# Moving normalizations from VectorE to ScalarE and weight remainders from VectorE to GpSimd, in a three-stage kernel

### What does this kernel compute?

```python
x = x + tanh(g_xattn) * cross_attention(layernorm(x), ctx, ctx, ...)      # 16 heads
X = layernorm(x)
nx = rmsnorm(X, g1)                                # input of the self attention, 4 heads
X = X + self_attention(nx) @ Wo.T
nx = rmsnorm(X, g2)                                # input of router and experts
logits = nx @ Wr.T + expert_bias
topw, topi = top_k(softmax(logits), 2); topw = softmax(topw)
moe = swiglu(nx, shared) + sum_over_2(topw * swiglu(nx, expert[topi]))
x = x + tanh(g_ffn) * (X + moe)
```

### What was edited?

Six things are moved. The normalization ahead of the self attention goes from VectorE to ScalarE, which scales the rows `xf` that GpSimd made, in place of the loaded rows. The second normalization (`normalize_moe`) goes from VectorE to ScalarE. The weight remainders (`w_low`) go from VectorE, four pieces of 384 columns, to GpSimd, one piece of 1,536. The logits are taken up at the start of the following body, and the routing's steps are put in another order and at other units, the rank matmuls at unit 4 in place of unit 1. The copy of the token rows (`copy_rows`) comes one body later. In the late part, the split of x for batch b + 2 is done where that of b + 1 was begun before, and the transfers and routing steps have a new order.

```diff
-STATS_AT, NORM1_AT = 6, 7
+STATS_AT, NORM1_AT = 4, 7
...
-    TASKS = {(0, "B"): ["V"], (0, "C"): ["X0"], (1, "A"): ["N"], (1, "B"): ["X1"], (1, "C"): ["W0"], (2, "B"): ["W1"],
-             (3, "C"): ["Q0"], (4, "C"): ["K"], (5, "C"): ["Q1"], (6, "B"): ["Y0"],
+    TASKS = {(0, "B"): ["V"], (0, "C"): ["X0"], (1, "B"): ["X1"], (1, "C"): ["W0"], (2, "B"): ["W1"],
+             (3, "C"): ["Q0"], (4, "A"): ["N"], (4, "C"): ["K"], (5, "C"): ["Q1"], (6, "B"): ["Y0"],
...
-    ROUTE_AT = {(0, "turned"): [0, 1], (0, "divided"): [2, 3, 4], (1, "turned"): [5, 6], (1, "divided"): [7, 8],
-                (2, "max"): [9, 10], (2, "turned"): [11, 12], (3, "max"): [13, 14], (3, "turned"): [15]}
+    ROUTE_AT = {(0, "divided"): [0, 1], (2, "divided"): [2, 3, 4], (3, "divided"): [5, 6, 7], (4, "max"): [8, 9],
+                (4, "turned"): [10, 11], (4, "divided"): [12], (5, "divided"): [13, 14, 15]}
...
     def load_x(sp, b):
-        past(sp, xn_ready, QT * b)
         past(sp, xf_ready, QT * b)
+        past(sp, xn_ready, b)
...
+            if lo < -1:
+                route["copy_rows"](sp, b - 2, xn2, (xn2_ready, b - 1))
+            if hi == 1:
+                experts["const_loads"](sp)
...
             if lo < 0:
-                route["copy_rows"](sp, b - 1, xn2, (xn2_ready, b))
                 store_base(b - 1)
...
-            chain(pool.tensor_tensor(both, r2, rstd, ALU.mult))
             past(pool, xf_stored, 16 * b)
+            past(pool, xn_ready, b)
...
             if lo < 0:
                 rms(b - 1)
+                experts["w_low"](pool, b - 1, 0, bear_wait)
             if lo < -1:
                 route["scatter"](pool, b - 2)
...
+        def normalize(b):                                   # ScalarE
+            past(act, xT_turned, 2 * b)
+            act.wait_ge(xf_ready, QT * b + QT)
+            for t in range(QT):
+                ins = act.mul(xn[:, t, :], xf[:, t, :], r_small[:, 4, t:t + 1])
+            ins.then_inc(xn_ready, 1)
+
+        def normalize_moe(b):
+            act.wait_ge(rms_step, 2 * b + 2)
+            past(act, moe_turned, 2 * b)
+            past(act, route["rows_copied"], 32 * b)
+            for t in range(QT):
+                ins = act.mul(xn2[:, t, :], x2[:, t, :], rms2[:, 1, t:t + 1])
+            ins.then_inc(xn2_ready, 1)
...
-                if u in (0, 2) and lo < -1:
-                    route["exponentials"](act, b - 2, u // 2)
                 if u in (2, 3) and lo < 0:
                     square_sums(b - 1, u - 2)
-                if u in (3, 4, 5, 6) and lo < 0:
-                    experts["w_high"](act, b - 1, 0, u - 3)
+                if u in (1, 3) and lo < -1:
+                    route["exponentials"](act, b - 2, u // 2)
+                if u in (1, 2, 4, 6) and lo < 0:
+                    experts["w_high"](act, b - 1, 0, (1, 2, 4, 6).index(u))
+                if u == 5 and lo < 0:
+                    normalize_moe(b - 1)
+                if u == 6 and hi >= 2:
+                    normalize(b + 2)
...
-        def normalize(b):                                   # VectorE
-            dve.wait_ge(r_step, 7 * b + 7)
-            past(dve, xT_turned, 2 * b)
-            for t in range(QT):
-                dve.tensor_scalar(xn[:, t, :], xt[:, t, :], mv[:, t, 0:1], r_small[:, 5, t:t + 1],
-                                  ALU.subtract, ALU.mult).then_inc(xn_ready, 1)
...
                 if live(u, 2, lo, hi):
                     maxima(b, u)
+                if u == 0 and lo < -1:
+                    dve.wait_ge(logits_done, b - 1)
+                    route["take_logits"](dve, b - 2, ps_m)
...
-                if u == 5 and lo < 0:
-                    normalize_moe(b - 1)
-                if u == 6 and hi >= 2:
-                    normalize(b + 2)
                 if u == 7 and lo < 0:
                     make_base(b - 1)
-                    dve.wait_ge(logits_done, b)
-                    route["take_logits"](dve, b - 1, ps_m)
-                if u in (3, 4, 5, 6) and lo < 0:
-                    experts["w_low"](dve, b - 1, 0, u - 3)
...
         load_x(sp, 2)
+        route["copy_rows"](sp, B - 2, late["xn2"], (late["xn2_ready"], B - 1))
...
         load_base(2, 5)
+        load_x(sp, 4)
         route["copy_rows"](sp, B - 1, late["xn2"], (late["xn2_ready"], B))
-        load_x(sp, 4)
...
-    def w_low(dve, e, k, i):
-        dve.wait_ge(hi_ready, PIECES * e + i + 1)
...
+    def w_low(pool, e, k, bear_wait):
+        pool.wait_ge(hi_ready, PIECES * e + PIECES)
+        bear_wait(11 if not isinstance(e, int) or e < B - 1 else e + 13 - B)
+        at = bass.ds(e * W_ALL, W_ALL)
+        pool.tensor_tensor(w_lo[:, at], stage[:, k, :], w_hi[:, at].bitcast(F32), ALU.subtract).then_inc(lo_ready, 1)
...
             for b in range(3, B):                           # late part, ScalarE
                 ex["silu"](act, b, 0)
                 ex["hd_high"](act, b, 0)
-                if b == 3:
-                    route["exponentials"](act, B - 1, 1)
-                if b + 1 < B:
-                    ex["xd_high"](act, b + 1)
                 ex["silu"](act, b, 1)
+                if b + 2 < B:
+                    ex["xd_high"](act, b + 2)
                 ex["hd_high"](act, b, 1)
-                if b in (4, 5):
+                if b in (3, 4):
                     for i in range(4):
-                        ex["w_high"](act, b + 3, (1, 0)[b - 4], i)
+                        ex["w_high"](act, b + 4, (1, 0)[b - 3], i)
```

More of the change, by code:

```diff
@@ L750, in self_stage @@
     mv = own("mv", [P, QT, 2])
-    r_small = own("r_small", [P, 6, QT])
+    r_small = own("r_small", [P, 5, QT])
     neg_max = own("neg_max", [P, 4, 2])
@@ L846, in freed @@
                 "Y": (moe_ready, 2 * b + i + 1), "L": (route["logits_ready"], b + 1),
-                "N": (route["step"], route["steps"] * b + 7)}[kind]
+                "N": (route["step"], route["steps"] * b + 12)}[kind]
     def all_bodies(eng, body, after=None):
@@ L912, in body @@
                 experts["load_w"](sp, B - 1, 1)
-                sp.wait_ge(xn_ready, QT * B)
+                sp.wait_ge(xn_ready, B)
                 for x in range(2):
@@ L922, in join @@
             cross["all_stored"](sp)
-            experts["const_loads"](sp)
         store_xf(0)
@@ L934, in gpsimd @@
             route["set_tick"](pool)
-        veps, rstd, square, ms, r2, both = (r_small[:, i, :] for i in range(6))
+        veps, rstd, square, ms, r2 = (r_small[:, i, :] for i in range(5))
         def bear_wait(n):
@@ L947, in chain @@
                 ins.then_inc(r_step, 1)
-                pool.wait_ge(r_step, 7 * b + step[0])
+                pool.wait_ge(r_step, 6 * b + step[0])
                 bear_wait(step[0])
@@ L984, in gpsimd @@
             all_bodies(pool, body)
-            late["gpsimd"](pool, rms)
+            late["gpsimd"](pool, rms, bear_wait)
     def scalar(act, k=None):
@@ L1058, in scalar @@
             all_bodies(act, body)
-            late["scalar"](act, task, copy_o, square_sums)
+            late["scalar"](act, task, copy_o, square_sums, normalize_moe)
+        elif k == NORM1_AT:
+            normalize(0)
         elif k in SIDE:
@@ L1074, in statistics @@
                 dve.bn_aggr(mv[:, t, :], stats[:, t, :]).then_inc(mv_done, 1)
-        def normalize(b):
-            dve.wait_ge(r_step, 7 * b + 7)
-            past(dve, xT_turned, 2 * b)
-            for t in range(QT):
-                dve.tensor_scalar(xn[:, t, :], xt[:, t, :], mv[:, t, 0:1], r_small[:, 5, t:t + 1],
-                                  ALU.subtract, ALU.mult).then_inc(xn_ready, 1)
[L1083 to L1089, removed]
         def maxima(b, u):
@@ L1167, in vector @@
             all_bodies(dve, body)
-            late["vector"](dve, add_res, normalize_moe, make_base, logits_done)
+            late["vector"](dve, add_res, make_base, logits_done)
         elif k == STATS_AT:
             statistics(0)
-        elif k == NORM1_AT:
-            normalize(0)
     def tensor(pe, k=None, had=None):
@@ L1181, in task @@
                 if i == 0:
-                    pe.wait_ge(xn_ready, QT * b + QT)
+                    pe.wait_ge(xn_ready, b + 1)
                 for t in range(QT):
@@ L1414, in vector @@
         elif n == 5:
+            dve.wait_ge(exp_done, 2 * b + 1)
+            mark(dve.tensor_reduce(total[:, :], weight[:, :, :], AX.X, ALU.add))
+        elif n == 6:
+            done(5)
+            mark(dve.reciprocal(total[:, :], total[:, :]))
+        elif n == 7:
+            done(6)
+            mark(dve.scalar_tensor_tensor(out=apart[:, :], in0=weight[:, :, 1], scalar=-1.0, in1=total[:, :],
+                                          op0=ALU.add, op1=ALU.mult))
+        elif n == 8:
+            dve.wait_ge(exp_done, 2 * b + 2)
+            mark(dve.tensor_scalar(first[:, :], ratio[:, :], 1.0, None, ALU.add))
+        elif n == 9:
+            done(8)
+            mark(dve.reciprocal(first[:, :], first[:, :]))
```

(100 more changed lines are left out.)

### What does the profiler show before the change?

How to read it: one execution, slowest core, us unless ns; L and a number is a source line. 1 busy time by engine, 2 the same in 40 slices (tenths; PEclk the granted TensorE clock), 3 DMA queues, 4 the chain that set the end, 5 groups by cost and what they waited for, 6 DMA issues and landing times.

```text
span 1336.3 us, 23977 instructions
## 1 busy us (share of the span) xinstructions
PE 1164.9 (87%) x6640; PEld 738.3 (55%) x6641; DVE 916.6 (69%) x2143; ACT 682.3 (51%) x1503; POOL 297.0 (22%) x530
## 2 busy tenths in 40 slices
PE   3899999999999999988879889888889879999970
PEld 2344545455454545443555566556568657888860
DVE  4777777777777786743657678667766556666655
ACT  2166666665656565656535545555645334444430
POOL 1001001010101010033220633541233203444440
PEclk9599999999999999989988999999989889999995
DMA  4313332322323232222044144233437432333329
GB/s 111 80 26 73 64 89 64 84 59 61 76 62 87 63 87 64 65 66 72 17 121 148 50 150 166 98 109 140 155 104 266 140 103 65 103 96 101 99 77 375
DMA packets 68823, 134.82 MB, mean 101 GB/s; under 512 B 13216, under 2 KB 37152, under 8 KB 68768
## 3 DMA queue, kind: packets, MB, share of 16 engines
q1 hardware_dynamic: 61088, 112.05, 29.6%
q0 software_dynamic: 6528, 17.90, 3.7%
q10 hardware_dynamic: 1152, 4.19, 0.8%
HBM read 61.16 MB, written 40.98 MB: 76 GB/s over the span
## 4 chain that ended last, share of the span: by engine, by line
PE 61%; DVE 17%; issue 6%; DMA 6%; ACT 4%; SPq 3%; POOL 1%; DVEq 1%; ACTq 0%; POOLq 0%
PE at_ps_s L632 10%; PE at_ps_o L655 8%; PE at_ps_s L1944 8%; PE at_ps_t L643 6%; DVE xa_row_max L516 6%; PE at_ps_m L1931 2%; DVE sa_neg_max L1095 2%; PE at_ps_t L1230 2%; PE at_ps_m L612 2%; PE at_ps_m L1194 2%; PE at_ps_m L1206 2%; PE at_ps_m L579 2%; PE at_ps_o L1244 2%; DMA mo_xT<-x_moe_scratch 2%; DMA mo_y_in<-rows_y_scratch 2%
## 5 line engine op out<-in xcount | busy, mean ns | idle before, releaser
L516 DVE TENSOR_REDUCE xa_row_max<-at_ps_s 128x1 f32<-128x512 f32 x512 | 329.6, 686 | 145.4 <-PE at_ps_s L632 144.3
L412 ACT ACTIVATE xa_probs<-at_ps_t 128x512 f32<-128x512 f32 x512 | 285.1, 597 | 187.0 <-PE at_ps_t L643 186.1
L632 PE MATMUL at_ps_s<-xa_k_slab,xa_q_slab 96*128 96x512 f32 x512 | 249.1, 493 | 19.7 <-DMA xa_q_slab<-xa_q_lo 8.8
L643 PE MATMUL at_ps_t<-xa_q_slab,xa_k_slab 100*128 100x512 f32 x512 | 211.1, 416 | 0.4 <-ACT xa_probs L412 0.4
L632 PEld LDWEIGHTS at_ps_s<-xa_k_slab,xa_q_slab 96*128 96x128 f32 x512 | 100.6, 197 | 184.5 <-DVE xa_row_max L516 151.1
L655 PE MATMUL at_ps_o<-xa_probs,xa_v_aug 128*32 128x512 f32 x1024 | 137.2, 608 | 1.0 <-ACT xa_probs L412 0.9
L643 PEld LDWEIGHTS at_ps_t<-xa_q_slab,xa_k_slab 100*128 100x128 f32 x512 | 97.8, 192 | 23.9 <-ACT xa_probs L412 11.8
L333 POOL TENSOR_TENSOR xa_tick<-xa_tick 128x1 f32<-128x1 f32 x40 | 7.7, 192 | 452.0 <-PE at_ps_o L655 372.7
L1230 PEld LDWEIGHTS at_ps_t<-xa_ident,sa_probs 128*128 128x128 f32 x512 | 61.3, 149 | 48.0 <-DVE sa_probs L1105 32.7
L1230 PE MATMUL at_ps_t<-xa_ident,sa_probs 128*128 128x128 f32 x512 | 72.9, 289 | 16.0 <-DVE sa_probs L1105 16.0
L1752 ACT ACTIVATE mo_s_act<-at_ps_s 128x256 f32<-128x256 f32 x72 | 27.7, 385 | 106.5 <-PE at_ps_s L1944 106.5
(11 more groups left out here) (218 smaller groups left out, 2393.2 us busy)
## 6 DMA issues: line engine op xcount, KB each, us to landing
mo_x_tiles<-rows_x_scratch SPq DMA_DIRECT2D x72, 129.0 KB, 2.1
xa_k_slab<-xa_k_hi SPq DMA_DIRECT2D x128, 64.0 KB, 2.4
xa_q_slab<-xa_q_hi SPq DMA_DIRECT2D x64, 128.0 KB, 2.4
ro_x_rows<-sa_xn SPq DMA_DIRECT2D x16, 512.0 KB, 4.1
mo_y_in<-rows_y_scratch SPq DMA_DIRECT2D x16, 512.0 KB, 8.7
mo_stage<-in_w13T SPq DMA_DIRECT2D x9, 512.0 KB, 6.4
xa_xt<-in_x SPq DMA_DIRECT2D x8, 512.0 KB, 3.4
xa_k_slab<-xa_k_lo SPq DMA_DIRECT2D x64, 64.0 KB, 2.3
```

The source lines that it names most:

```text
L412: act.activation(probs[:, i % 8, :], ps_t[:, i % T_BANKS, :], ACT.Exp, scale=DK ** -0.5).then_inc(exp_done, 1)
L516: dve.tensor_reduce(row_max[:, par, t, c:c + 1], ps_s[:, i % S_BANKS, :], AX.X, ALU.max).then_inc(max_done, 1)
L632: pe.matmul(ps_s[:, i % S_BANKS, :], q_slab[0:96, 2 * p + c // 2, t * P:(t + 1) * P], k_slab[0:96, HP * p + c, :], start=True, stop=True). ...
L643: pe.matmul(ps_t[:, i % T_BANKS, :], k_slab[0:100, HP * p + h, c * P:(c + 1) * P], q_slab[0:100, 2 * p + h // 2, :], start=True, stop=True ...
```

### What were the times without the change?

| | before |
|---|---|
| time, median of 3 runs | 1335.55 us (1334.6 to 1337.24) |
| the profiled execution: its own time / its span | 1338.18 us / 1336.3 us |
| TensorE matmuls busy | 1164.9 us, 87% of the span |
| VectorE busy | 916.6 us, 69% |
| ScalarE busy | 682.3 us, 51% |
| GpSimd busy | 297.0 us, 22% |
| mean granted TensorE clock | 0.946 |
| 700 to 950 us, busy of 250 us | TensorE 221.1, VectorE 182.6, ScalarE 137.1, GpSimd 88.4 us |

### What was predicted before the run?

TensorE was taken as the limit in self attention, though not a full one, waiting mostly on VectorE chains; 8 us there plus 5 us in the shared expert's stretch made 13 us less: 1322 us, range 1304 to 1340.

### Did it help?

Run time went up by 0.91%.

| | before | after |
|---|---|---|
| time, median | 1336.68 us (6 runs, 1334.6 to 1341.41) | 1349.18 us (6 runs, 1347.85 to 1351.98) |
| ratio to before | | 1.0091, 95% interval 1.0072 to 1.0110 |
| span of the profiled execution | 1336.3 us | 1347.4 us |
| 700 to 950 us: TensorE, VectorE, ScalarE, GpSimd busy | 221.1, 182.6, 137.1, 88.4 us | 222.9, 171.0, 150.0, 96.3 us |
| VectorE busy, whole span | 916.6 us | 900.0 us |

The kernel became slower by 0.9%. The forecast was 1322 us, faster.

A forecast was written before the change was run, and what follows sets the result against it.

The forecast's parts named there:

- 8 us gained in the self attention: Self attention: most of TensorE's wait on the divided probabilities and some start-up slack go, 1 us in each of 8 batches.
- VectorE is relieved by 5 us a batch: Self attention, VectorE: per batch four normalizations of 0.408 us, as many of the second kind, four remainders of 0.558 us leave.
- 7.3 us for a remainder on GpSimd: Self attention, GpSimd: 1,536 columns of remainders take about 7.3 us, fitting a body of about 42 us beside the scatter.
- 5 us gained in the shared expert's stretch: Shared expert: x's transfer no longer stands behind the scatter and the last scatter starts earlier; 5 of 12 us taken.
- The way to the other side: Late GpSimd operation delays the next weights' load, ScalarE stalls each batch 2 us, about 1343 us; chance of slower overall 0.19.

### Why was the prediction wrong?

The main cause of the slowdown is a line that the prediction never priced. Operands are split into a high part (ScalarE) and a low part, the remainder. The change moves the split of x to two batches ahead, in front of the high part of h of the current batch; h is what the shared expert's second matmul takes in. In the shared expert's stretch batch 6's x is transferred only after the last scatter of token rows, so ScalarE, which works in order, stood 11.25 us at that split while the high part of h of batch 4 was ready; TensorE's waiting for h grew from 3.3 to 20.1 us. Putting the splits of the last two batches back alone took the ratio to before from 1.0091 to 1.0036, some 7 us; putting only these early splits into the kernel before made it 0.40% slower. The second cause is the two last weight remainders on GpSimd: VectorE's operations on the tile tables stood still beside them. Those two on VectorE again gave 4.5 us by themselves, hardly clear of the noise, and 0.37% on top of the splits put back: both undone together gave the time of before (ratio 0.9999, 0.9985 to 1.0012).

Not all of the 18.6 us by which that stretch grew is waiting. TensorE stood still for 10.6 us more, net of 10.4 us of waiting for x that went away, and the same matmuls took it 90.9 us in place of 82.9, at a mean granted clock of 0.84 in place of 0.91.

- **8 us gained in the self attention, since TensorE no longer waits for VectorE's divided probabilities: right.** From the first copy of the keys to the last score matmul it took 371.8 us in place of 379.6, and the wait of 9.7 us (700 to 950 us) is gone. Over the whole of it TensorE's idle time fell from 50.4 to 40.1 us. That 8 was met to 0.2 us is luck: in five further traces of kernels with this part of the change, the same stretch took 368.0 to 374.8 us.
- **VectorE is relieved by 5 us a batch, 2.2 us of it the remainders: wrong in the second half.** In each of the six bodies of the changed kernel's trace from 712 to 955 us, the two divisions that stand beside GpSimd's remainder take 3.28 or 3.29 us in place of 0.88. One of them, on VectorE:

```profile
712.53 0.68 DVE L1150 COPY sa_pT<-at_ps_t 128x512 f32<-128x512 f32 x1
713.13 0.15 DVE L1111 RECIPROCAL sa_r_inv<-sa_r_sum 128x2 f32<-128x2 f32 x1
713.32 3.29 DVE L1114 TENSOR_SCALAR sa_probs<-sa_probs,sa_r_inv 128x512 f32<-128x512 f32 x2
```

and the remainder, on GpSimd:

```profile
712.49 3.44 POOL L1771 TENSOR_TENSOR mo_w_lo<-mo_stage,mo_w_hi 128x1536 fp32r<-128x1536 f32 x1
```

  The copy, which reads PSUM, and the small reciprocal run at their usual time beside it; the division, from SBUF to SBUF, ends only after 715.9, where GpSimd ends. Given: four times 0.558, that is 2.23 us; taken: 2.41 us. What relieved VectorE is what else left it, the normalizations above all: its busy time from 700 to 950 us fell from 182.6 to 171.0 us, some 2.2 us in a batch's 48 us. The Trainium skill, "SBUF — State Buffer", section "Who interferes with whom", has this: VectorE operations in a mode with two ports, or with two inputs in SBUF, share a port pair with GpSimd, and whoever comes second is blocked until the other's instruction ends. The trace agrees with that, down to the kinds of operation that were held and that were not.
- **7.3 us for a remainder on GpSimd, inside a body of 42 us: too high**, it took 3.44 us, and VectorE took 1.75 us for the same columns when it had them. The body is longer than was said, 48 us from one batch's remainder to the next, so that it fits was right. The Trainium skill, "GPSIMD Engine Reference", section "Engine selection", gives about twice VectorE's time for two inputs; the runs agree.
- **5 us gained in the shared expert's stretch, as a transfer of x (of batch 4, at 1039.93 us before) no longer stands behind a scatter of token rows and the last scatter starts earlier: this step failed.** That transfer did start 11 us earlier (its issue at 1028.67), but the last scatter began at 1051.98 us (1052.43 before) and the transfer of batch 6 behind it at 1065.32 (1064.40 before). The step took an earlier start of one transfer for an earlier end of the stretch, whose end is tied to the last scatter; and it did not ask what now stands in front of what on ScalarE. The stretch took 120.3 us in place of 101.7, so a gain put at 5 us was a loss of 18.6.
- **The way to the other side, ScalarE stalled by a late load of the next weights behind the GpSimd remainder, 1343 us: not what happened.** ScalarE did wait for that load, 20.2 us in all from 620 to 985 us, but the self attention became shorter all the same. The stall was of the same kind, an engine in order behind a late transfer, at another transfer.

What stays open: with both causes undone the self attention is still shorter (374.8 us in that trace, 379.6 before), but the time is not, and the shared expert's stretch takes 108.7 us where it took 101.7. The last scatter did not come earlier, so the lead was used up before it. The changed kernel's trace shows where, on ScalarE, whose copy of the transposed tokens (`sa_moeT`; below, the second half of the last batch) the logits are made from. The kernel before:

```profile
1025.77 0.69 ACT L1006 ACTIVATE sa_moeT<-at_ps_m,sa_g 128x512 f32<-128x512 f32 x1
...
1028.57 1.05 ACT L1722 CAST mo_x_hi<-mo_xT 128x1024 fp32r<-128x1024 f32 x1 [0.89 <-DMA mo_xT<-x_moe_scratch]
```

The changed kernel:

```profile
1026.34 1.04 ACT L1725 CAST mo_x_hi<-mo_xT 128x1024 fp32r<-128x1024 f32 x1 [3.47 <-DMA mo_xT<-x_moe_scratch]
...
1027.81 0.68 ACT L1009 ACTIVATE sa_moeT<-at_ps_m,sa_g 128x512 f32<-128x512 f32 x1
```

The transposes were done at 1022.7 us (1024.3 before), but the copy now stands behind the split of batch 3, which waited 3.47 us for its transfer, and the last matmul of the logits starts at 1031.8 us (1028.5 before). So the same early split, at batch 3, has turned a lead of 1.6 us into a lag of 3.3 us there; batch 2's split, too, waited 4.71 us (1.14 before). What putting these two back would give in time was not tried. With the transfer of batch 6 taken out from behind the scatter, and the two remainders on VectorE, the ratio was 0.9982 (0.9962 to 1.0003), so part of the lead is probably lost at the last scatter.

### What carries over to other kernels?

When work is moved earlier in an engine's order, look up what it waits for and when that lands: an operation that is set two batches ahead is only free if its data is there, or else it holds all that stands behind it. Work handed from VectorE to GpSimd may be no relief for VectorE: here two divisions from SBUF to SBUF beside each remainder lost 2.41 us, where 2.23 us had been taken away. Look at what VectorE runs beside it (here a copy from PSUM was not held), or leave the work where it was. A gain in one stretch is kept only if the next stretch's last release moves too.

### What did the runs show of the hardware that was not expected?

A VectorE operation that is held can be held by more than one GpSimd instruction, as one trace shows, with the split of x put back alone: the cast of 8 columns was on VectorE from 1064.09 to 1071.4 us, while GpSimd, with instructions close behind each other, ran a remainder, a tiny addition and a second remainder that started at 1067.91, long after the cast. The Trainium skill ("SBUF — State Buffer", same section) speaks of one instruction that the second comer waits for; here it was two long ones, 7.33 us for an operation that took 0.16 us in five other traces. Not every operation is held: 128x512 from PSUM ran in 0.68 us beside the same remainder that held 128x512 from SBUF, and a reduction of 128x256 in SBUF took 0.42 us beside a remainder, as before, while the product of 64 columns behind it was held for 3.08 us.
